# Loads of the node stages issued from GpSimd's queue, and a third buffer slot in the first layer

### Which function is being tuned?

```python
for l in range(2):
    feats = [_gat(h, gat_W[l, r], gat_asrc[l, r], gat_adst[l, r], gat_bias[l, r], ...) for r in range(4)]
    comb = jnp.concatenate([h] + feats, axis=1)
    z = jnp.tanh(comb @ mlp_W1[l] + mlp_b1[l]) @ mlp_W2[l] + mlp_b2[l]
    z = z + h
    mu = jnp.mean(z, axis=-1, keepdims=True)
    var = jnp.var(z, axis=-1, keepdims=True)
    h = (z - mu) / jnp.sqrt(var + EPS) * ln_g[l] + ln_b[l]
```

### Which lines change?

SyncE keeps the loads of the residuals (and, in the second layer, of `xc_dram`). The loads of products and corrections go to GpSimd's queue: first one for each slot, then, in the loop over chunks, the load of chunk c+n-1 stands ahead of the wait for the variance of chunk c and its power. n is the number of slots, 3 in the first layer and 2 in the second. Each slot has a semaphore of its own that counts on through both layers. GpSimd waits for the last stores of the base stage and for both scatters before its first load.

```diff
+        s_node_u = [sem(f"s_node_u{k}") for k in range(3)]
+        s_node_r = [sem(f"s_node_r{k}") for k in range(3)]
+        RING = (3, 2)
...
-        n_us = [[pool_slots[0][0], area(10 * CN * D, CN, D)], [pool_slots[0][0], pool_slots[1][1]]]
-        n_z = [pool_slots[0][1], pool_slots[1][0]]
-        n_f = [area(SPARE + s * CN * D, CN, D) for s in range(2)]
+        n_us = [[pool_slots[0][0], area(10 * CN * D, CN, D), area(11 * CN * D, CN, D)], [pool_slots[0][0], pool_slots[1][1]]]
+        n_z = [pool_slots[0][1], pool_slots[1][0], area(13 * CN * D, CN, D)]
+        n_f = [area(SPARE + s * CN * D, CN, D) for s in range(2)] + [area(14 * CN * D, CN, D)]
...
         def sp_node(sp, l):
-            def load_u(c):
-                if c >= 2:
-                    sp.wait_ge(ph["tr"], ph.upto("tr", groups_done(l, c - 2, False)))
-                    sp.wait_ge(ph["u"], ph.upto("u", c - 1))
-                sp.dma_start(flat(n_us[l][c % 2]), chunk(u_dram, c, D, CN)).then_inc(ph["uin"][c % 2], 16)
-
-            def load_f(c):
-                sp.dma_start(flat(n_f[c % 2]), chunk(corr_dram[1], c, D, CN)).then_inc(ph["uin"][c % 2], 16)
+            n = RING[l]
 
             def load_r(c):
-                if c >= 2:
-                    sp.wait_ge(ph["h"], ph.upto("h", c - 1))
-                sp.dma_start(flat(n_z[c % 2]), chunk(r_dram, c, D, CN)).then_inc(ph["rin"][c % 2], 16)
+                if c >= n:
+                    sp.wait_ge(ph["h"], ph.upto("h", c - n + 1))
+                sp.dma_start(flat(n_z[c % n]), chunk(r_dram, c, D, CN)).then_inc(s_node_r[c % n], 16)
...
         def pool_node(gp, l):
-            pool_rstd(gp, NODE[l])
+            ph, n = NODE[l], RING[l]
+
+            def load(c):
+                if c >= n:
+                    gp.wait_ge(ph["tr"], ph.upto("tr", groups_done(l, c - n, False)))
+                    gp.wait_ge(ph["u"], ph.upto("u", c - n + 1))
+                gp.dma_start(flat(n_us[l][c % n]), chunk(u_dram, c, D, CN)).then_inc(s_node_u[c % n], 16)
+                gp.dma_start(flat(n_f[c % n]), chunk(corr_dram[1], c, D, CN)).then_inc(s_node_u[c % n], 16)
+
+            for c in range(NCHUNK - 3, NCHUNK):
+                gp.wait_ge(*base_store(l, c))
+            for d in range(2):
+                gp.wait_ge(s_scattered[d], 16 * TE * (l + 1))
+            for c in range(n):
+                load(c)
+            for c in range(NCHUNK):
+                if n <= c + n - 1 < NCHUNK:
+                    load(c + n - 1)
+                s = c % 2
+                gp.wait_ge(ph["var"], ph.upto("var", c + 1))
+                GP.tensor_tensor(small[0:P, 4 + s, :], small[0:P, 2 + s, :], power[0:P, 1:2].broadcast_to([P, CN]), ALU.pow).then_inc(ph["rstd"], 1)
```

More of the change, by code:

```diff
@@ L308, in build @@
         s_base_store = [sem(f"s_base_store{k}") for k in range(3)]
-        NODE = runs(sems("node", ("tr", "trc", "mm", "u", "th", "z", "sq", "red", "var", "rstd", "h", "y"), ("uin", "rin")), L,
+        NODE = runs(sems("node", ("tr", "trc", "mm", "u", "th", "z", "sq", "red", "var", "rstd", "h", "y")), L,
                     dict(tr=3 * NCHUNK, trc=3 * NCHUNK, mm=3 * NCHUNK, u=NCHUNK, th=NCHUNK, z=NCHUNK, sq=NCHUNK, red=NCHUNK,
-                         var=NCHUNK, rstd=NCHUNK, h=NCHUNK, uin=16 * NCHUNK, rin=16 * NCHUNK // 2))
+                         var=NCHUNK, rstd=NCHUNK, h=NCHUNK))
+        s_node_u = [sem(f"s_node_u{k}") for k in range(3)]
+        s_node_r = [sem(f"s_node_r{k}") for k in range(3)]
+        RING = (3, 2)
         s_node_x = [sem(f"s_node_x{k}") for k in range(3)]
@@ L501, in sp_node @@
             for c in range(2):
-                load_u(c)
                 load_r(c)
             sp.wait_ge(s_scattered[1], 16 * TE * (l + 1))
-            for c in range(2):
-                load_f(c)
+            if n > 2:
+                load_r(2)
             for c in range(NCHUNK + 2):
@@ L513, in sp_node, with ring_value @@
                     sp.dma_start(flat(n_x[c % 3]), chunk(xc_dram, c, D, CN)).then_inc(s_node_x[c % 3], 16)
-                if 2 <= c + 1 < NCHUNK:
-                    load_u(c + 1)
-                    load_f(c + 1)
                 if c >= 2:
-                    if c < NCHUNK:
-                        load_r(c)
+                    if n <= c + n - 2 < NCHUNK:
+                        load_r(c + n - 2)
             for c in range(NCHUNK - 3, NCHUNK):
                 sp.wait_ge(*node_store(l, c))
+        def ring_value(l, c, per):
+            s = c % RING[l]
+            return per * (c // RING[l] + 1 + (len(range(s, NCHUNK, RING[0])) if l else 0))
         def sq_count(c, k):
@@ L844, in tanh @@
                     act.wait_ge(ph["u"], ph.upto("u", c + 1))
-                    A.activation(n_us[l][c % 2], n_us[l][c % 2], ACT.Tanh).then_inc(ph["th"], 1)
+                    A.activation(n_us[l][c % RING[l]], n_us[l][c % RING[l]], ACT.Tanh).then_inc(ph["th"], 1)
             def square_z(c):
@@ L849, in square_z @@
                     act.wait_ge(ph["z"], ph.upto("z", c + 1))
-                    square(n_z[c % 2])
+                    square(n_z[c % RING[l]])
             def square_r(c):
@@ L1216, in z @@
                     q = next(at)
-                    pe_turn(pe, ph, q, PAIRS[j], n_us[l][c % 2], 8 * j)
+                    pe_turn(pe, ph, q, PAIRS[j], n_us[l][c % RING[l]], 8 * j)
                     finish()
@@ L1798, in u_rows @@
                 def u_rows(c):
-                    s = c % 2
-                    dve.wait_ge(ph["uin"][s], ph.upto("uin", 32 * (c // 2 + 1)))
+                    s = c % RING[l]
+                    dve.wait_ge(s_node_u[s], ring_value(l, c, 32))
                     tt(n_us[l][s], n_us[l][s], n_f[s], ALU.add)
@@ L1804, in z_rows @@
                 def z_rows(c):
-                    s = c % 2
-                    dve.wait_ge(ph["rin"][s], ph.upto("rin", 16 * (c // 2 + 1)))
+                    s = c % RING[l]
+                    dve.wait_ge(s_node_r[s], ring_value(l, c, 16))
                     dve.wait_ge(ph["mm"], ph.upto("mm", groups_done(l, c, False)))
@@ L1813, in h_rows @@
                     dve.wait_ge(ph["rstd"], ph.upto("rstd", c + 1))
-                    tt(n_z[s], n_z[s], cols(small[0:P, 4 + s, :]), ALU.mult)
-                    tt(n_z[s], n_z[s], rows_of(g_row[l], CN), ALU.mult)
+                    z = n_z[c % RING[l]]
+                    tt(z, z, cols(small[0:P, 4 + s, :]), ALU.mult)
+                    tt(z, z, rows_of(g_row[l], CN), ALU.mult)
                     if l:
                         dve.wait_ge(s_node_x[c % 3], 16 * (c // 3 + 1))
-                        tt(x, n_z[s], x, ALU.add)
+                        tt(x, z, x, ALU.add)
                     else:
@@ L1821, in h_rows @@
                             dve.wait_ge(*node_store(l, c - 3))
-                        tt(x, n_z[s], rows_of(be_row[l], CN), ALU.add)
+                        tt(x, z, rows_of(be_row[l], CN), ALU.add)
                     done(ph["h"])
```

### What did one profiled run look like?

One profiled execution on the slowest core, in us unless ns is written; L12 is line 12 of the kernel. 1 busy time (PEld: TensorE's weight loads), 2 busy tenths in 40 slices (PEclk: granted clock), 3 DMA queues, 4 the chain that ended last, 5 costly groups with the idle time before them and its releaser, 6 DMA issues.

```text
span 5143.3 us, 34802 instructions
## 1 busy us (share of the span) xinstructions
PE 1616.2 (31%) x8230; PEld 1356.3 (26%) x8230; DVE 2746.3 (53%) x5257; ACT 997.8 (19%) x1421; POOL 3069.9 (60%) x2679
## 2 busy tenths in 40 slices
PE   0116342242554413322504256587000145200000
PEld 0015331232444412322404145587000033200000
DVE  7771167572125675014656601576887355677265
ACT  0003210011222201211201023354023022233000
POOL 2777677777752257776787777321057776077422
PEclk9999996685775655555958678776555566555555
DMA  3131211003555511122110056553145611000233
GB/s 133 25 129 34 78 33 26 21 16 113 217 216 196 193 47 29 38 58 53 30 25 17 15 177 223 214 205 133 69 148 174 191 23 21 0 14 16 75 122 116
DMA packets 176243, 471.12 MB, mean 92 GB/s; under 512 B 57174, under 2 KB 73695, under 8 KB 176112
## 3 DMA queue, kind: packets, MB, share of 16 engines
q1 hardware_dynamic: 72752, 296.79, 16.8%
q0 software_dynamic: 83200, 81.09, 7.5%
q10 hardware_dynamic: 20160, 91.76, 4.3%
HBM read 257.09 MB, written 220.92 MB: 93 GB/s over the span
## 4 chain that ended last, share of the span: by engine, by line
POOL 44%; DVE 20%; issue 16%; PE 9%; DMA 6%; ACT 4%; DVEq 1%; SPq 0%; ACTq 0%; POOLq 0%
POOL arena L645 25%; POOL corr_dram L674 13%; PE ps L1022 6%; DVE arena L1317 6%; POOL agg_dram L690 5%; DVE pool_b L1317 3%; DVE pool_a L1317 3%; DVE scratch L1326 2%; DMA agg_dram<-arena 2%; DVE small L1326 2%; PE ps L1145 2%; DMA pool_a<-in_x 1%; DMA pool_b<-in_x 1%; POOL small L700 1%; DVE arena L1663 1%
## 5 line engine op out<-in xcount | busy, mean ns | idle before, releaser
L674 POOL DMA_INDIRECT corr_dram<-arena,out_i x800 | 874.2, 1093 | 260.3 <-issue 260.3
L1317 DVE TENSOR_TENSOR arena<-arena 128x40 f32<-128x40 f32 (+5 forms) x551 | 328.5, 615 | 1181.9 <-ACT arena L718 1085.4
L718 ACT ACTIVATE tr<-ps 128x256 f32<-128x256 f32 (+1 forms) x760 | 383.2, 511 | 1461.8 <-PE ps L1059 853.8
L700 POOL TENSOR_TENSOR small<-small,power 128x20 f32<-128x20 f32 x60 | 211.6, 3526 | 746.7 <-DVEq L1311 746.7
L645 POOL DMA_INDIRECT arena<-pair_dram,pair_i x400 | 458.5, 1146 | 162.4 <-issue 127.4
L645 POOL DMA_INDIRECT arena<-point_dram,src_i x200 | 235.8, 1179 | 264.5 <-DMA point_dram<-pool_b 203.9
L690 POOL DMA_INDIRECT agg_dram<-arena,out_i x200 | 242.4, 1212 | 228.0 <-DVEq L1311 164.7
L1317 DVE TENSOR_TENSOR pool_b<-pool_b 128x128 f32<-128x128 f32 (+1 forms) x1275 | 316.6, 290 | 22.2
L645 POOL DMA_INDIRECT arena<-in_x,dst_i x200 | 203.8, 1019 | 151.1 <-DVEq L1311 90.5
L1022 PE MATMUL ps<-base_w,tr 128*128 128x256 f32 x800 | 232.3, 437 | 105.9 <-ACT tr L718 105.9
L645 POOL DMA_INDIRECT arena<-point_dram,dst_i x200 | 224.5, 1122 | 60.9 <-issue 60.9
(11 more groups left out here) (291 smaller groups left out, 4845.4 us busy)
## 6 DMA issues: line engine op xcount, KB each, us to landing
arena<-corr_dram SPq DMA_DIRECT2D x80, 640.0 KB, 5.6
corr_dram<-pool_a SPq DMA_DIRECT2D x40, 640.0 KB, 8.1
u_dram<-arena ACTq DMA_DIRECT2D x40, 640.0 KB, 6.7
r_dram<-arena ACTq DMA_DIRECT2D x40, 640.0 KB, 8.7
pair_dram<-arena SPq DMA_DIRECT2D x20, 820.0 KB, 3.4
corr_dram<-arena,out_i POOLq DMA_INDIRECT x800
xc_dram<-arena ACTq DMA_DIRECT2D x20, 640.0 KB, 9.9
pool_a<-u_dram SPq DMA_DIRECT2D x20, 640.0 KB, 5.2
```

The lines of the kernel that those rows point to most:

```text
L674: gp.indirect_dma_start(corr_dram[d], bass.IndirectOffsetOnAxis(ap=out_i[d][0:P, t:t + 1], axis=0), G[d][:, t, 0:D], None, bounds_check=li ...
L700: GP.tensor_tensor(small[0:P, 4 + s, :], small[0:P, 2 + s, :], power[0:P, 1:2].broadcast_to([P, CN]), ALU.pow).then_inc(ph["rstd"], 1)
L718: return A.activation(dst, src, ACT.Copy)
L1317: link(V.tensor_tensor(o, x, y, op), w)
```

### What were the times without the change?

| what | value |
|---|---|
| time, median of 3 | 5137.35 us |
| the profiled execution, its own time | 5145.06 us |
| its span in the trace | 5143.3 us |
| busy: VectorE, GpSimd, TensorE matmuls, ScalarE | 53%, 60%, 31%, 19% of the span |
| first layer's node stage, 1549 to 1846 us: VectorE / GpSimd busy | 187.66 / 73.46 us of 297.00 |
| second layer's node stage, 3252 to 3600 us: VectorE / GpSimd / TensorE busy | 248.49 / 70.53 / 266.92 us of 348.00 |
| DMA bandwidth in the two stages | 177 and 182 GB/s |

### What was predicted before the run?

The prediction took no load to bound either loop before, and a new second-layer loop through GpSimd's power, issues and landing after. 90 us of longer rounds less 5 us at the starts gave 5137 + 85 = 5222 us, range 5188 to 5262.

### What happened to the run time?

Run time went up by 2.1%.

The changed kernel took 5244.07 us (median of 4 runs, 5242.99 to 5251.96) against 5137.89 us of the kernel before (median of 4): a ratio of 1.021, 95% interval 1.0192 to 1.0227, or 106 us more. The forecast was 5222 us, range 5188 to 5262.

The account below looks back on a forecast made before the run.

Parts of the forecast that it names:

- No load bounded either loop before: Both node stages before the change: no load bounds the loop; the first layer's product load goes out 15 us before its add.
- The new round of 20.3 to 21.6 us: Second layer's node stage: add to power 10.23, power 3.52, issues 1.4, landing 5.1 to 6.4 us make one round.
- start of the second issue behind the power: GpSimd's queue, second layer: the second load starts 1.4 us after the power, estimated by scatters at 1.09 plus 0.33 us.
- landing: Second layer's second load: lands after 6.4 us if like the correction's load before, 5.1 us if like the product's.
- 4.3 to 5.6 us for each of 18 rounds, 90 us: Second layer's node stage: chunks 2 to 19 each pay the longer round, 78 to 101 us in all, say 90 us.
- A gain of 5 us at the starts of the two stages: Starts of both node stages: first chunk's product and correction are issued first rather than last, 5 us off for both together.
- a third slot had nothing to take away: First layer's node stage: adds come right behind VectorE's own work, so a third slot leaves the loop about as it is.
- The way to the other side: Second layer: issues and landing under 2.2 us, load in time, about 5132 us; given little, faster by over 0.2% at 0.03.

### Why was the forecast right about the cause, and where its terms were off?

The main cause of the 106 us (5137.89 to 5244.07 us, ratio 1.021, 1.0192 to 1.0227) is the place of the loads in GpSimd's program in the second layer, and only to a small part the queue they go through. With two slots the load of chunk k+1 was issued behind the power of chunk k-1 (the variance to the power of -0.5, 3.5 us on GpSimd), which needs the variance that VectorE makes late in round k; the next round begins with the add that needs this load. That closed a loop of 20.72 us a round where 15.55 us had been enough: each of these adds waited 4.2 to 9.8 us for its load, where none had waited for a load before. Issuing these loads one place earlier, on the same queue and with the same two slots, took 5145.24 us against 5144.08 us of the kernel before on the same chip (ratio 1.0003, 0.9994 to 1.0013). Holding SyncE's loads back behind the same power, with none of the stage's loads on GpSimd's queue, took 5236.14 us (ratio 1.0179, 1.0162 to 1.0196), with rounds of 20.39 us. Between that run and the changed kernel the traces differ by 6.3 us at the start of the second layer's stage and by 0.33 us a round.

**No load bounded either loop before: held.** In the second layer the adds waited 0.28 us, for VectorE's own work (from the second add of the stage on). In the first layer the load of a product went out 15 us ahead of its add, and changing this layer alone took 5140.33 us, ratio 0.9999 (0.9989 to 1.0009).

**The new round of 20.3 to 21.6 us: held, at 20.72 us.** Its terms: add to power 10.14 us (forecast 10.23), power 3.55 us (3.52), start of the second issue behind the power about 0.5 us (forecast 1.4, estimated by indirect scatters of 1.09 us; a plain load took 0.53 to 0.60 us of GpSimd), landing 6.1 us (5.1 to 6.4). The term of the issue was too large by 0.9 us, but the landing came out near its upper bound. Together they make 20.3 us. The mean is 20.72 us because the first of the 17 steps took 23.37 us, where the power came 13.41 us behind the add, and because in some others the load landed later (steps of up to 22.11 us).

**4.3 to 5.6 us for each of 18 rounds, 90 us: 7 us too small.** Rounds 3 to 19 cost 20.72 - 15.55 = 5.17 us each, 88 us for 17. The forecast took one interval of 15.94 us for every round before, while their mean was 15.55: some are shorter. And the round into the loop was not like the others: from the add of chunk 0 to that of chunk 2 it had been 15.21 us and became 24.66 us, 9.45 us more. Together that is 97 us; the forecast's bounds of 78 to 101 us hold it.

**A gain of 5 us at the starts of the two stages: this step failed.** Its reason was that product and correction of the first chunk would now be issued first rather than last. Before, though, SyncE had issued the products while GpSimd was still scattering; on GpSimd's queue they can only follow the last scatter. From that scatter's issue to the first add it was 6.06 us before and 12.58 us after, so 6.5 us were lost there. With SyncE loading the second layer again it was 6.19 us. In the first layer no gain at the start is shown: from the base stage's last addition to the first add it was 18.87 us before and 18.24 us after, but 18.31 us in another run that left this layer unchanged and 18.19 to 18.52 us in three more that had it changed. Behind its start the first layer's node stage did gain, 2.9 us from its first power to its last, 1.7 us of it in the last round (11.95 to 10.29 us between the last two powers), where a third slot for the residuals took away a wait of 3.70 us and the power came to be waited for instead, and most of the remainder in rounds of 13.54 us where they had been 13.60. The forecast had said that a third slot had nothing to take away.

The sum by the traces is 97 + 6.5 - 2.9 = 101 us, against 106 us in the times, whose interval reaches from 99 to 117 us. The forecast of 85 us was 21 us short; 7 of them are the loop's, and 9 the two ends' (a loss of 3.6 us instead of a gain of 5). The remaining 5 us are within the uncertainty of the times; the forecast's range, 74 us wide, took in what was missing from its sum.

**The way to the other side, with issues and landing within 2.2 us and the load still in time: it did not happen.** From the power's end to the add that needed the load it was 6.0 to 8.4 us, 6.6 us in a typical round. What brought the time back was not a faster load but an earlier one.

One more run, between these cases, shows that the kernel's time follows the round: with the issues moved from behind the power to between variance and power, the mean round fell by 3.3 us, from 20.72 to 17.41 us, and the kernel took 5186.3 us (ratio 1.0085, 1.0068 to 1.0101), 58 us less than the changed kernel.

The Trainium skill, page DMA: Bandwidth & Descriptors, section Anatomy of one DMA — SWDGE (gpsimd) path, fits one load from GpSimd's queue as 2.0 us plus its bytes by 436 KB per us; for two loads of 640 KB as one stream an estimate by it is 5.0 us. The trace does not agree: it shows 6.7 us, 0.57 us between the two issues and 6.1 to the second landing, with the load of `xc_dram` running beside; the measurement decides.

### What carries over to other kernels?

Before work is moved to another engine's queue, write down what already stands ahead of it in that engine's program, and what that in turn waits for: a prefetch placed behind a late result is no prefetch, and a second slot does not help it. One place earlier in the same loop can be the whole difference. Look also at what the new engine is busy with at the start of the stage, since a load that used to run beside its last work may now come behind it.

### What did the runs show of the hardware beyond that?

Which queue is faster for these loads came out differently in two pairs of runs, and what else was in flight differed too, so no run separates the queue from that. With GpSimd's loads issued one place earlier the product landed in 4.5 to 4.8 us and the correction in 5.9 us, where SyncE's had 5.1 to 5.2 and 6.4 us in the kernel before; the load of `xc_dram` beside them took 5.4 us instead of 4.0. The DMA issues of that run from 3300 to 3560 us:

```profile
arena<-xc_dram SPq DMA_DIRECT2D x16, 640.0 KB, 5.4
arena<-corr_dram POOLq DMA_DIRECT2D x15, 640.0 KB, 5.9
pool_b<-u_dram POOLq DMA_DIRECT2D x8, 640.0 KB, 4.5
...
pool_a<-u_dram POOLq DMA_DIRECT2D x7, 640.0 KB, 4.8
```

With the loads issued behind the power it was the other way: SyncE's landed in 4.5 us (product) and 5.9 us (correction), GpSimd's in 4.9 to 5.0 and 6.1 us. The run with SyncE's loads held back, 3300 to 3620 us:

```profile
arena<-corr_dram SPq DMA_DIRECT2D x16, 640.0 KB, 5.9
...
pool_a<-u_dram SPq DMA_DIRECT2D x8, 640.0 KB, 4.5
```

A plain load of 128 rows of 5 KB occupied GpSimd for 0.53 to 0.60 us, about half of an indirect scatter of 128 rows (0.98 us in the second layer's scatters). The Trainium skill, page DMA: Bandwidth & Descriptors, section SWDGE vs HWDGE vs iDMA, advises plain transfers to be issued by SyncE or ScalarE; by the ratio of 1.0003 with the loads on GpSimd's queue and issued early, following it is worth nothing that the times of this kernel show, though the trace has the 6.4 us longer start of the second layer's stage in that run too.
